# Value halves side by side in one matmul of an attention layer, with the low part added on its own

## The edit

The two halves of each head's values lie side by side (64 high, one of ones, 64 low), so that one matmul of 129 columns multiplies both by the exponentials' high half. Products with the low half land in columns of their own in PSUM, and VectorE adds them in a third operation, which waits for the first. The head stride of the values in SBUF grows from 66 to 130 elements, in place of two arrays.

```diff
--- before.py
+++ after.py
@@ -42,6 +42,7 @@
 SCALES = 9
 SPLIT_AT = 3
 VW = DH + 2
+VP = 2 * DH + 2
 VS = HD + 2
 NE = 16
 FF = 1024
@@ -91,8 +92,10 @@
         iota_f = sb("iota_f", [P, CS])
         diag = sb("diag", [P, NE * CS], F32R)
 
-        Vall = sb("Vall", [P, CT * 2 * H * VW], F16)
-        V_hi, V_lo = [Vall[:, :].rearrange("p (s j h d) -> p s j h d", s=2, j=CT, h=H)[:, n] for n in range(2)]
+
+        Vall = sb("Vall", [P, CT * H * VP], F16)
+        V_both = Vall[:, :].rearrange("p (j h d) -> p j h d", j=CT, h=H)
+        V_hi, V_lo = V_both[:, :, :, 0:DH + 1], V_both[:, :, :, DH + 1:2 * DH + 1]
         Pall = sb("Pall", [P, 2 * 2 * 2 * ROWS], F16)
         P_part = [[Pall[:, (2 * b + s) * 2 * ROWS:(2 * b + s + 1) * 2 * ROWS] for s in range(2)] for b in range(2)]
         Oacc = sb("Oacc", [P, H, VW])
@@ -262,6 +265,7 @@
         lo_turned = [sem(f"lo_turned{b}") for b in range(2)]
         pv_done = sem("pv_done")
         shrunk = sem("shrunk")
+        high_summed = sem("high_summed")
         summed = sem("summed")
         wT_ps = sem("wT_ps")
         wT_ready = sem("wT_ready")
@@ -792,11 +796,15 @@
             def add_values(i, k, par):
                 dve_.wait_ge(pv_done, i * HP + (k + 1))
                 dve_.wait_ge(shrunk, i * HP + (k + 1))
-                got = bk(WEIGHED, 2 * (DH + 1)).rearrange("p (h d) -> p h d", h=2)
+                got = bk(WEIGHED, 2 * (2 * DH + 1)).rearrange("p (h d) -> p h d", h=2)
                 pair = Oacc[:, 2 * k:2 * k + 2, :]
-                v.scalar_tensor_tensor(pair[:, :, 0:DH], got[:, :, 0:DH], value_inv[:, par:par + 1], pair[:, :, 0:DH],
-                                       ALU.mult, ALU.add)
-                v.tensor_tensor(pair[:, :, DH], pair[:, :, DH], got[:, :, DH], ALU.add).then_inc(summed, 1)
+                values = pair[:, :, 0:DH]
+                v.scalar_tensor_tensor(values, got[:, :, 0:DH], value_inv[:, par:par + 1], values, ALU.mult, ALU.add
+                                       ).then_inc(high_summed, 1)
+                v.tensor_tensor(pair[:, :, DH], pair[:, :, DH], got[:, :, DH], ALU.add)
+                dve_.wait_ge(high_summed, i * HP + (k + 1))
+                v.scalar_tensor_tensor(values, got[:, :, DH + 1:2 * DH + 1], value_inv[:, par:par + 1], values,
+                                       ALU.mult, ALU.add).then_inc(summed, 1)
 
             def block_(i, par, before=None, first=False, last=False):
                 for k in range(HP):
@@ -1011,13 +1019,12 @@
                     pe.wait_ge(lo_done, i * PER_CHUNK + (UNITS_BEFORE[k + 1] + 3 + STARTED))
                 skip_first(pe, summed, i * HP + k)
                 for e in range(2):
-                    acc = bk(WEIGHED)[:, e * (DH + 1):(e + 1) * (DH + 1)]
+                    acc = bk(WEIGHED)[:, e * (2 * DH + 1):(e + 1) * (2 * DH + 1)]
                     for j in range(CT):
                         h = 2 * k + e
                         hi, lo = [PT[b][s][:, (e * CT + j) * P:(e * CT + j + 1) * P] for s in range(2)]
-                        mm(acc, hi, V_hi[:, j, h, 0:DH + 1], j == 0, False)
-                        mm(acc[:, 0:DH], hi, V_lo[:, j, h, 0:DH], False, False)
-                        ins = mm(acc, lo, V_hi[:, j, h, 0:DH + 1], False, j == CT - 1)
+                        mm(acc, hi, V_both[:, j, h, 0:2 * DH + 1], j == 0, False)
+                        ins = mm(acc[:, 0:DH + 1], lo, V_hi[:, j, h, 0:DH + 1], False, j == CT - 1)
                 ins.then_inc(pv_done, 1)
 
             def turn_tail(n):
```

## The program it belongs to

```python
def _L0_xattn_ref(x, context, Wq, Wk, Wv, Wo):     # 16 heads of 64
    q, k, v = ...                                  # x @ Wq, context @ Wk, context @ Wv, by heads
    scores = jnp.einsum('bhld,bhrd->bhlr', q, k) * SCALE
    attn = jax.nn.softmax(scores, axis=-1)
    out = jnp.einsum('bhlr,bhrd->bhld', attn, v)
    ...
    return out @ Wo

x = x + _L0_xattn_ref(_layernorm(x), ctx_1024, ...)
x = x + _L0_attn_ref(_layernorm(x), ...)
x = x + _L0_ffn_ref(_layernorm(x), ...)
```

## Baseline

| what | value |
|---|---|
| median of 3 runs | 1010.58 us (1009.22 to 1015.63) |
| profiled execution | 1015.94 us, span 1014.2 us |
| TensorE busy | 908.8 us, 90% |
| ScalarE busy | 711.5 us, 70% |
| VectorE busy | 632.5 us, 62% |
| GpSimd busy | 575.6 us, 57% |
| DMA transposes' queue | 78.7% of 16 engines |

### Profiler output for the unedited kernel

How to read it: one execution, slowest core, us unless ns; L and a number is a source line. 1 busy time by engine, 2 the same in 40 slices (tenths; PEclk the granted TensorE clock), 3 DMA queues, 4 the chain that set the end, 5 groups by cost and what they waited for, 6 DMA issues and landing times.

```text
span 1014.2 us, 24473 instructions
## 1 busy us (share of the span) xinstructions
PE 908.8 (90%) x9246; PEld 513.8 (51%) x9246; DVE 632.5 (62%) x1331; ACT 711.5 (70%) x973; POOL 575.6 (57%) x378
## 2 busy tenths in 40 slices
PE   5698999999999999999999999999999999558685
PEld 3344555555555555545555555555555555347332
DVE  6665766766776667656766766766767666413341
ACT  4586878778787787867788787787778877604131
POOL 3184775857667585764867657585765856410000
PEclk9799999999999999999999999999999999858598
DMA  8069799797988779697697978969698787993196
GB/s 280 9 125 185 145 191 185 142 188 156 196 163 166 149 133 203 112 203 106 128 194 124 197 117 157 159 128 200 105 194 143 145 139 131 233 322 147 43 384 243
DMA packets 497345, 169.14 MB, mean 167 GB/s; under 512 B 460881, under 2 KB 492386, under 8 KB 497250
## 3 DMA queue, kind: packets, MB, share of 16 engines
q1 hardware_dynamic: 495890, 162.45, 78.7%
q10 hardware_dynamic: 1360, 5.24, 1.3%
HBM read 51.92 MB, written 0.13 MB: 51 GB/s over the span
## 4 chain that ended last, share of the span: by engine, by line
PE 35%; POOL 17%; issue 17%; DMA 11%; SPq 9%; ACT 7%; DVE 4%; POOLq 0%; ACTq 0%; DVEq 0%
PE pair L945 34%; POOL Pall L475 11%; DMA late_mem<-late_mem 6%; ACT late_mem L552 4%; POOL late_mem L469 4%; SPq L379 3%; SPq L374 2%; SPq L368 2%; DMA late_mem<-Pall 2%; DMA late_mem<-in_L_ffn_w_dram 1%; ACT Vall L518 1%; DMA bd<-in_L_ffn_w_dram 1%; SPq L349 1%; POOL late_mem L466 1%; POOL Oacc L479 1%
## 5 line engine op out<-in xcount | busy, mean ns | idle before, releaser
L945 PE MATMUL pair<-late_mem 128*128 128x448 f16 (+1 forms) x2520 | 534.9, 368 | 33.0 <-DVE late_mem L730 12.0
L475 POOL TENSOR_TENSOR Pall<-late_mem,Pall 128x1792 f16<-128x1792 f32 x112 | 401.7, 3587 | 258.2 <-ACT alpha L590 127.5
L945 PEld LDWEIGHTS pair<-late_mem 128*128 128x128 f16 x2520 | 238.8, 99 | 313.0 <-issue 35.0
L735 DVE SCALAR_TENSOR_TENSOR Vall<-pair,Vall 128x512 f16<-128x512 f32 x196 | 129.1, 687 | 193.5 <-ACT Vall L518 193.5
L552 ACT ACTIVATE late_mem<-pair,negmax,columns 128x896 f32<-128x896 f32 x224 | 233.4, 1097 | 3.0 <-DVE negmax L789 3.0
L513 ACT ACTIVATE late_mem<-pair 128x448 f16<-128x448 f32 x222 | 119.4, 544 | 153.9 <-PE pair L945 153.9
L588 ACT CAST Pall<-late_mem 128x1792 f16<-128x1792 f32 x112 | 191.3, 1708 | 0.0
L945 PEld LDWEIGHTS pair<-Vall,late_mem 128*128 128x128 f16 x4704 | 158.8, 98 | 45.3 <-issue 20.4
L945 PE MATMUL pair<-Vall,late_mem 128*128 128x65 f16 (+1 forms) x4704 | 162.5, 194 | 18.7 <-issue 9.9
L945 PE MATMUL pair<-late_mem,qT 64*128 64x448 f16 x1344 | 146.6, 351 | 13.2 <-issue 5.2
L730 DVE SCALAR_TENSOR_TENSOR late_mem<-pair,late_mem 128x448 f16<-128x448 f32 x222 | 131.4, 620 | 30.0 <-ACT late_mem L513 29.7
(11 more groups left out here) (158 smaller groups left out, 403.1 us busy)
## 6 DMA issues: line engine op xcount, KB each, us to landing
late_mem<-in_L_ffn_w_dram SPq DMA_DIRECT2D x15, 1024.0 KB, 10.9
late_mem<-in_ctx_dram SPq DMA_DIRECT2D x14, 896.0 KB, 6.2
early<-in_L_ffn_w_dram SPq DMA_DIRECT2D x6, 1024.0 KB, 7.6
late_mem<-in_L_ffn_w_dram ACTq DMA_DIRECT2D x5, 1024.0 KB, 11.2
late_mem<-Pall SPq DMA_TRANSPOSE x224, 4.2
Wo_sb<-in_L_ffn_w_dram SPq DMA_DIRECT2D x2, 1024.0 KB, 8.1
bd<-in_L_ffn_w_dram SPq DMA_DIRECT2D x2, 1024.0 KB, 7.8
early<-in_L_xattn_Wk_dram SPq DMA_DIRECT2D x1, 1024.0 KB, 7.4
```

The lines of the kernel that those rows point to most:

```text
L475: pool.tensor_tensor(P_part[b][1], P32[b], P_part[b][0], ALU.subtract).then_inc(plo_ready, 1)
L735: v.scalar_tensor_tensor(value_at(V_lo, half, j, DH), projected(at), KV_SCALE, value_at(V_hi, half, j, DH), ALU.mult, ALU.subtract).then_i ...
L945: return pe.matmul(out_, lhsT, rhs, start=start, stop=stop, skip_group_check=True)
```

## A guess before measuring

TensorE was taken to bound the chunk loop. Of 15 us saved in matmuls, about a third went to longer context waits, with VectorE's addition mostly hidden, leaving 10 us: 1001 us, 8 times in 10 between 989 and 1016.

## On the chip

The edit cost 1.1% of the run time.

The changed kernel takes 1024.97 us (median of five executions, 1015.71 to 1026.75), the kernel before 1010.58 us beside it. The ratio is 1.0113, with a 95% interval of 1.0079 to 1.0147: slower by 1.1%.

What follows compares the result with a forecast made beforehand.

Steps and rivals of the forecast that it cites:

- The change streams no fewer columns: TensorE's matmuls per head and tile: 65+64+65 columns become 129+65, saving one matmul of three, 11 to 22 us, taken as 15.
- second witness: TensorE's long matmuls: 18 with 448 columns take 208 ns each against 187, a surplus called similar to some 7 ns.
- VectorE's third operation, 38 us in all, is mostly hidden: VectorE's addition, about 0.34 us, uses up idle time before the next pair's maxima, which begin about 0.4 us late.
- ScalarE's key copy: ScalarE's copy ahead of its exponentials, ending some 0.4 us after the maxima are ready, so most of their delay is hidden.
- A third of the gain becomes a longer wait for the context: Once a chunk TensorE waits for the transposed context, through GpSimd and the DMA queue; about a third of the gain goes there.
- The strongest way to the other side: Maxima, key splits and ring of banks pass 0.4 us to TensorE in most steps; net loss 11 to 17 us, about 1024.
- I expect 10 us to remain: The whole kernel's net gain, after the matmul saving, VectorE's mostly hidden addition and the longer context wait: 10 us.

Runs made afterwards that it cites:

- second profile of the changed kernel: The changed kernel run once more with no edit: 1025.01 us median, ratio 1.0128; its profiled execution took 1027.15 us.

## Afterwards

### Why the prediction was wrong

The forecast was 1001 us, a gain of 10 us, and the kernel took 1024.97 us against 1010.58 us.

**The main cause of the measured outcome is the address of the tiles behind the values' array, which the forecast had no term for.** The new array is 448 bytes a partition smaller, so the largest tile behind it, `late_mem`, which holds the context and every result of a DMA transpose, begins 64 bytes past a multiple of 256, where it began on one. The kernel before with 64 unused bytes put in, and nothing else, took 1033.53 us (ratio 1.0232, interval 1.0196 to 1.0268). The changed kernel with 448 unused bytes at the end of the array, and nothing else, took 1002.7 us (ratio 0.9937, interval 0.9913 to 0.9961). The cost of the address is thus 22 to 24 us by the medians (1.8 to 2.3% by the ratios, each against the kernel before beside it), and it hides a gain of 7 us.

The path of that cost is in the traces. The transposes of a chunk's context landed in a median of 4.0 us before and 4.6 us with the moved tiles; each chunk waits for them once; and TensorE's wait for them between 60 and 860 us went from 11.8 us to 21.3 and 24.0 us in two profiles of the changed kernel, and to 27.6 us in the kernel before with moved tiles. Moved back, it was 9.9 us. The engines' own operations kept their durations when only the tiles moved, so it is the DMAs that the address slows.

Behind several of the longer waits comes a second loss: the granted clock was at its lower level for a few microseconds (mean 0.76 over 7 us), 24 matmuls took 6.7 us instead of 5.03 us, and the chunk took some 2 us longer. This happened five times in the loop in a profile of the changed kernel of 1027.15 us and not once in one of 1015.71 us. The kernel before had it twice in its profile, and the changed kernel with the addresses kept not once.

Together the two losses account for what the loop lost. In those two profiles of the changed kernel the last transpose of the exponentials' high half, at the end of the loop, starts at 902.9 and 892.5 us, where it starts at 881.5 us with the addresses kept: 21.4 and 11.0 us. The longer waits are 14.1 and 11.4 us of that, and the five slow stretches, at some 1.7 us of matmul time each, another 8 us in the first; that is about the whole. Of the distance between the profiled spans (25.1 and 13.6 us) only 3.7 and 2.6 us lie behind the loop, where the experts' weights land later.

What in the address matters was not tried apart. Only two places of `late_mem` were run, on a multiple of 256 bytes and 64 past one, so the runs don't show how large the step is that counts. The Trainium skill, in "DMA: Bandwidth & Descriptors", section "How a descriptor splits into AXI transactions", says that a DMA reads in transactions of at most 256 bytes that must each begin on a multiple of 256, so that a transfer beginning elsewhere fetches bytes that it throws away. The traces fit in direction: the context's transposes, whose source and destination both came off the 256-byte grid, land 0.6 us later. By that rule the size of the loss depends on how long the pieces are into which a transfer is cut, and no trace shows that. On the side that counts the traces disagree. The exponentials' transposes have a source that was off that grid in the kernel before as well (128 bytes past a multiple of 256) and only their destination came off it; they land in a median of 4.2 us before and 4.3 us after, which points at the side that is read. But loads from HBM, whose source the move leaves where it was, became slower too: with the tiles moved by 64 bytes and nothing else changed, the raw context landed in 6.6 us instead of 6.2 us, and the weights of 128 KB that come in at the start in 4.6 us instead of 4.3 us. So the side that is written seems to count as well. The mechanism stays open, since no run moved one side of a transpose alone.

Point by point:

- **"The change streams no fewer columns" and saves 11 to 22 us, taken as 15.** The mechanism was right, and the size too large: the touched matmuls keep TensorE busy 162.5 us before and 157.8 us after, 4.7 us less, or 3 ns for each of 1568 matmuls saved; the forecast had 7 to 14 ns. It divided the 1.43 us of 42 matmuls by 42, but that stretch ends with the last matmul's own duration, 193 ns. The 41 steps before it take 1.24 us, 30 ns each, which is 3 ns above the 27 ns of 65 columns. Its second witness was misread: of the 18 matmuls that it takes for ones of 448 columns, 6 have 512 (a unit of values), so their 208 ns hold no surplus of 21 ns, which would not have been similar to 7 either. In time, the merging was worth more than the busy time: with the matmul of 129 columns taken apart, at otherwise equal code, the kernel took 1037.65 us against 1025.01 us. The touched matmuls are busy 7.5 us longer there, and the idle time before the scores that follow is 5.3 us longer. That is with the third addition in place; against the kernel before, with the addresses kept, the whole change gained 6.9 us. The Trainium skill, in "TensorE: Matmul & The Clock Gate", section "Wait — 56ns, not 53.3ns?", gives about 2.5 ns as a matmul's fixed cost beside its columns at full clock. By that figure the saving would be an estimated 4 us, and the busy time in the trace, 4.7 us, agrees.
- **VectorE's third operation, 38 us in all, is mostly hidden.** This held, and more fully than was said. The idle time before the maxima fell from 43.1 to 9.1 us, as forecast, and leaving the addition out changed 1025.0 to 1024.4 us at the moved addresses and 1002.7 to 1002.4 us at the old ones. The row that the forecast names for ScalarE's key copy is that of the exponentials; the key copy ahead of them ended at 501.53 us, 0.4 us after the maxima were ready at 501.17 us, so its figure stands.
- **A third of the gain becomes a longer wait for the context.** The wait was named rightly as the place to look, and the reason was wrong: with the old addresses it shrank from 11.8 to 9.9 us, so the change by itself doesn't lengthen it, and with the new ones it doubled, for a cause outside the argument.
- **The strongest way to the other side was put at 1024 us**, which is the time that came, but by VectorE's queue. That mechanism was not at work, and the agreement is luck: key splits cost TensorE 8.9 us of waits after and 11.9 us before, and without the third addition the kernel took 1024.42 us.

The step that failed is the last of the sum, "I expect 10 us to remain". It took every DMA's duration over from the profile before, while the change resized a tile that lies ahead of all their sources and destinations. What the runs showed in its place is 22 us for 448 bytes (1025.0 against 1002.7 us). With the addresses kept, the gain was 6.9 us where the sum had 10; that it came so near is partly luck, since the saving in busy time was 4.7 us and not 15, and the 5 us of longer wait that were taken off it did not come.

### What to carry to other kernels

A change to the size of one tile moves every tile allocated after it. Ask of every resized tile whether the others keep their offset within 256 bytes, above all those that DMA transposes read and write, and pad it to keep them; 448 unused bytes were worth 22 us here. Other offsets than 0 and 64 were not tried. When a kernel with an edit is slower and no term of the edit explains it, add unused bytes to the kernel before: that separates the address from the edit in one run. And when the DMAs of untouched lines land later in their fastest case too (3.5 and 4.1 us), look at their addresses before you look for contention.

### What the runs showed of the hardware that was not expected

- The same transpose inside SBUF landed in 3.8 to 4.1 us (medians of three kernels) with its tile on a multiple of 256 bytes, and in 4.6 to 4.7 us (five profiles of four kernels) with it 64 bytes past one. Loads from HBM into tiles that moved by the same 64 bytes landed later as well (896 KB in 6.6 us instead of 6.2 us, 128 KB in 4.6 us instead of 4.3 us), while the exponentials' transposes, whose source lay off a multiple of 256 in every kernel, hardly changed (4.2 and 4.3 us).
- In the second profile of the changed kernel, the granted clock was at the lower level behind four waits of 2.06 to 2.14 us and one of 1.93 us, and at the upper level behind another of 1.93 us, one of 2.02 us and the six shorter ones. In the kernel before with moved tiles, a wait of 3.40 us was followed by matmuls at full speed, and in the changed kernel with the matmul taken apart one of 1.79 us by matmuls at the lower level (24 in 6.72 us). So the length of a wait alone doesn't tell, and two executions of one kernel differed by 11 us.
- One profile of a kernel can miss its loss: the first one of the changed kernel, 1015.71 us, was the fastest of nine executions, five and four together, and each of these two sets has a median of 1025 us.
